# Where in an octet the decay exponents of three heads are computed, in a Mamba-2 block on one core

### Which function is being tuned?

```python
proj = jnp.einsum('bld,ed->ble', u, W_in)
...
A_log = -jax.nn.softplus(A_log)
conv = conv_b + sum((xp[:, w:w + L, :] * conv_w[:, w] for w in range(D_CONV)))
xBC = jax.nn.silu(conv)
...
A_cumsum = jnp.cumsum(A, axis=-1)
L = jnp.exp(_segsum(A))
Y_diag = jnp.einsum('bclhn,bcshn,bhcls,bcshp->bclhp', C, B, L, X)
```

### What was edited?

Before, the first slot of an octet (slot 0, 8, 16, 24) makes the exponents of two heads, slot 1 none, and every other slot one. After it, the first slot makes three and slots 1 and 2 none. In the first slot of an octet, slot 0 of the pass apart, the first head's exponents still stand ahead of the slot's projection; the second's stand right behind the projection, ahead of the products with the chunk states (`y_from_state`), and the third's behind these. ScalarE and GpSimd follow `LEAD`.

```diff
-LEAD = [3, 2, 2, 2, 2, 2, 2, 2]
+LEAD = [4, 3, 2, 2, 2, 2, 2, 2]
...
             def attend(n, i, tail=False):
 
                 ahead = ahead_of(n, i, tail)
-                if n == 0 or tail:
-                    for ii, g in ahead[:-1]:
-                        decay_exponents(ii, g)
+                for ii, g in ahead[:-1] if n == 0 or tail else ahead[1:-1]:
+                    decay_exponents(ii, g)
                 now = None if tail and n >= LAG else heads_at(n, i)
...
                     if n < XT:
                         project(i, 2 * n)
-                    if n:
-                        for ii, g in ahead_of(n, i)[:-1]:
-                            decay_exponents(ii, g)
+                    if n and len(ahead_of(n, i)) > 1:
+                        decay_exponents(*ahead_of(n, i)[0])
                     project(i, seq(n), lambda: some_states(n, i, "projecting"))
```

### Where does the old version spend its time?

One profiled execution on the slowest core, in us unless ns is written; L12 is line 12 of the kernel. 1 busy time (PEld: TensorE's weight loads), 2 busy tenths in 40 slices (PEclk: granted clock), 3 DMA queues, 4 the chain that ended last, 5 costly groups with the idle time before them and its releaser, 6 DMA issues. The chain is left out here.

```text
span 1474.8 us, 29384 instructions
## 1 busy us (share of the span) xinstructions
PE 1206.2 (82%) x10296; PEld 924.1 (63%) x10296; DVE 1064.3 (72%) x1991; ACT 778.6 (53%) x1150; POOL 406.9 (28%) x489
## 2 busy tenths in 40 slices
PE   2788888887988798878877987798789874999995
PEld 2556656665656566656655655565566553899995
DVE  6767867877787778777976796678767854566754
ACT  2465556546664665466545654565556551545542
POOL 2022112311231123112311231123112320476675
PEclk9889989999999999999999999999989976999998
DMA  6000000000000000000000000000000021021111
GB/s 204 7 2 2 16 8 17 16 17 8 16 16 17 8 16 16 17 8 16 17 16 8 16 31 2 8 16 31 2 8 16 16 87 45 22 86 43 60 54 43
DMA packets 33715, 38.76 MB, mean 26 GB/s; under 512 B 2708, under 2 KB 32180, under 8 KB 33072
## 3 DMA queue, kind: packets, MB, share of 16 engines
q1 hardware_dynamic: 33152, 35.92, 7.8%
q0 software_dynamic: 432, 1.05, 0.4%
HBM read 28.83 MB, written 9.18 MB: 26 GB/s over the span
## 5 line engine op out<-in xcount | busy, mean ns | idle before, releaser
L1164 DVE SCALAR_TENSOR_TENSOR bc<-p_proj,cw,bc 128x510 f32<-128x510 f32 (+2 forms) x768 | 566.3, 741 | 203.4 <-ACT bc L779 196.0
L950 POOL TENSOR_SCALAR_AFFINE_SELECT decay<-decay 128x512 f32<-128x512 f32 x256 | 162.5, 635 | 909.3 <-ACT decay L817 909.3
L779 ACT ACTIVATE bc<-p_proj,cb,cw 128x512 f32<-128x512 f32 x256 | 198.3, 775 | 323.7 <-PE p_proj L465 323.7
L465 PE MATMUL p_proj<-xh_hi,w_hi 128*128 128x512 f32 x544 | 257.7, 474 | 48.1 <-DVE bc L1164 31.9
L465 PE MATMUL p_proj<-xh_lo,w_hi 128*128 128x512 f32 x544 | 224.1, 412 | 0.0
L465 PE MATMUL p_proj<-xh_hi,w_lo 128*128 128x512 f32 x544 | 223.3, 410 | 0.0
L817 ACT ACTIVATE decay<-p_d 128x512 f32<-128x512 f32 x256 | 152.1, 594 | 117.0 <-PE p_d L550 116.4
L1170 DVE TENSOR_TENSOR decay<-p_g,decay 128x512 f32<-128x512 f32 x256 | 174.4, 682 | 31.6 <-PE p_g L564 14.5
L564 PEld LDWEIGHTS p_g<-bc 64*128 64x128 f32 x2048 | 131.6, 196 | 66.6 <-issue 37.8
L564 PE MATMUL p_g<-bc 64*128 64x128 f32 x2048 | 155.8, 293 | 20.5 <-DVE decay L1170 20.0
L465 PEld LDWEIGHTS p_proj<-xh_hi,w_hi 128*128 128x128 f32 x544 | 109.8, 202 | 94.3 <-DVE bc L1164 45.2
(11 more groups left out here) (156 smaller groups left out, 1947.5 us busy)
## 6 DMA issues: line engine op xcount, KB each, us to landing
x_in<-u SPq DMA_DIRECT2D x9, 512.0 KB, 3.9
bc<-w_tiles SPq DMA_DIRECT2D x4, 1088.0 KB, 12.3
z_raw<-u SPq DMA_DIRECT2D x8, 512.0 KB, 3.8
x_dram<-u_norm SPq DMA_DIRECT2D x8, 512.0 KB, 3.0
x_in<-x_dram SPq DMA_DIRECT2D x8, 512.0 KB, 3.9
x_res<-x_dram SPq DMA_DIRECT2D x8, 512.0 KB, 4.2
out<-y SPq DMA_DIRECT2D x8, 512.0 KB, 3.0
d_mov<-cs_dram SPq DMA_DIRECT2D x64, 12.0 KB
```

The source lines that it names most:

```text
L465: r = nc.tensor.matmul(out, x, y, start=(k == 0 and m == 0), stop=(last and m == 2))
L779: nc.scalar.activation(dst, p_proj[m % 2][:], ACT.Identity, bias=cb[:, m:m + 1], scale=cw[:, m, TAPS - 1:TAPS]).then_inc(s_tap3, 1)
L950: pool.affine_select(out=v, in_=v, compare_op=ALU.is_ge, fill=0.0, base=0, pattern=[[0, NBC], [1, P]], channel_multiplier=-1).then_inc(s_m ...
L1164: nc.vector.scalar_tensor_tensor(out=d3[:, :, shift:], in0=src[:, :, :SEQ - shift], scalar=cw[:, m, w:w + 1], in1=d3[:, :, shift:], op0=AL ...
```

### How long did it take before?

| | before |
|---|---|
| median of 3 runs (lowest to highest) | 1477.27 us (1473.18 to 1486.7) |
| profiled execution, its span | 1476.52 us, 1474.8 us |
| TensorE busy | 1206.2 us (82%) |
| VectorE busy | 1064.3 us (72%) |
| ScalarE busy | 778.6 us (53%) |
| GpSimd busy | 406.9 us (28%) |
| exponents into `p_d`, TensorE busy; idle before them | 105.1 us; 70.3 us, of which 49.9 us until ScalarE's exponential |
| exponentials, ScalarE busy, 256 of them | 152.1 us, 594 ns each |
| mean granted TensorE clock | 0.934 |

### Faster or slower?

Run time went up by 0.69%.

The kernel became a little slower. In 20 runs of each the median rose from 1477.76 to 1488.89 us, a ratio of 1.0069 (95% interval 1.0044 to 1.0095). Beside the experiments it was 1485.2 us against 1473.9, a ratio of 1.0098 (1.0059 to 1.0137). Ratios and intervals leave out runs more than 1.5% above the fastest of the same kernel, so they differ a little from the quotient of the medians.

What follows compares the result with a forecast made beforehand. TensorE was taken to bound most slots, ScalarE slots 1 to 3 of an octet. ScalarE's -0.3 us and TensorE's +0.3 us gave 0 to +0.3 us an octet, at most +10 us in 32: 1480 us, range 1461 to 1495.

Steps and rivals of the forecast that it cites:

- its small sum: Per octet: -0.3 us on ScalarE's path, +0.3 us on TensorE's; expected 0 to +0.3 us, at most +10 us in 32.
- the first slot delays the next projection by about 1.5 us: Octet's first slot: state products (1.09 us) follow the wait instead of hiding it, then a third head's 0.39 us.
- ScalarE gains 1.79 us in slot 10: Slot 10's table load and exponential leave the stretch ahead of slot 11's tap, 1.79 us; the load only moves behind it.
- the scores of slot 11 start 1.5 us later: TensorE, slot 11: scores move by +1.5 us, 1.17 us of wait behind them go; +0.3 us an octet.
- the prediction's rival: The +1.5 us is absorbed, as TensorE waits anyway at a pass's start; faster by over 1% had chance 0.15.
- The strongest way to the other side: The +1.5 us is absorbed, some 1 us saved in each octet, about 1446 us; faster by over 1% had chance 0.15.

Runs made afterwards that it cites:

- the wait alone: Kernel before, with the second head's exponents put ahead of the state products in an octet's first slot; 1508.3 us against 1473.9, ratio 1.0239.

### Why was the prediction right, and what it missed?

The measured outcome has one main cause: the change gives back nearly all that it wins. With the second head's exponents moved ahead of the state products and nothing else changed, the kernel took 1508.3 us against 1473.9, 34 us more (ratio 1.0239). With the exponents, exponential and mask of the head in the second SiLU slot left out from the second pass on, it took 1435.24 us, 39 us less (0.9731); as that work is done nowhere else, this is an upper bound of what clearing the slot is worth. A third head's exponents in the first slot lengthen it by another 0.3 us (4.53 us with the wait alone, 4.85 changed), an estimated 9 us in 28 octets. So 34 + 9 - 39 leaves about 4 us, less than these measurements can tell from nothing, as the intervals of the first and the last reach some 10 us to either side.

The excess of 11 us goes with TensorE's clock. With the new wait filled by matmuls of no use in passes 2 to 8 the kernel took 1471.88 us against 1474.59 before (0.9992, interval 0.996 to 1.0025), while the changed kernel took 1485.2 against 1473.9 (1.0098, 1.0059 to 1.0137), and slots 16 to 23 kept a granted clock of 1.00 in six of seven passes instead of three. With the order of before put back in these slots alone it took 1474.12 us against 1472.7 (1.002, 0.9985 to 1.0056).

Point by point:

- The prediction said 1480 us, within 1%, with a range of 1461 to 1495. Measured were 1488.89 and 1485.2 us. It had the sign of its small sum right and the size too small: at most 10 us forecast, 11 measured in either series. That the time stayed inside the range is in part luck: the clock's share, which was not foreseen, was no larger than this.
- It said that the first slot delays the next projection by about 1.5 us, as state products no longer hide the wait and a third head follows. The tap-to-tap time of slot 8 rose from 3.50 to 4.85 us, 1.35 us. Right.
- It said that ScalarE gains 1.79 us in slot 10, as a table load and an exponential leave the way of the next tap. The slot fell from 4.45 to 2.55 us, 1.90 us. Right, but not all of it counts: slot 11 grew from 4.01 to 4.55 us at full clock, since the tap behind it waits for TensorE in both kernels (1.23 and 1.24 us). The load now lies behind the tap of slot 11, and the tap of slot 12 does not wait for it. The Trainium skill (ScalarE: Activation LUTs, What ACT_TABLE_LOAD costs) gives about 1283 ns for a load; the trace agrees, 1.28 us.
- It said that on TensorE's path the scores of slot 11 start 1.5 us later, and 1.17 us of wait behind them go, +0.3 us. The scores started 12.09 us after the tap of slot 8 instead of 10.74, 1.35 later, and from them to the tap of slot 12 it took 4.83 us instead of 6.19, 1.36 less. The step is right and comes out at nothing.
- Its sum, 0 to +0.3 us an octet, holds at full clock for slots 8 to 15 (32.14 us in the fastest pass from the second on, 32.16 before) and for a pass as a whole (143.37 us, before 143.06, summed from the shortest gap of each slot). It does not for slots 16 to 23, which take 32.51 us instead of 31.93.
- The step that was mis-sized is that sum's silence on two things. One is the clock. Idle time of TensorE was counted only at its own length; in slots 16 to 23 four of seven passes have stretches at 1.2 GHz, behind waits of 1.36 and 1.75 us, and the octet takes 35.6 us instead of 32.5, on the mean 1.75 us a pass, 12 us in seven. The other is a pass's start, where the prediction's rival put the waits down as free, "TensorE waits anyway". They are not: 1.01 us of wait, then the state products at half clock, 1.97 us instead of 1.09, and the third head come ahead of the first projection, and the gap from the last tap of B or C in a pass to the first in the next grows from 14.24 to 15.83 us on the mean. The rest of a pass is 1.0 us faster in these traces, so that 2.32 us a pass are left.
- The strongest way to the other side, 1446 us by absorbed waits, did not come about: the wait, put in alone, lengthens slots 8, 16 and 24 by 1.0 us each and a pass's start by 1.25 us.

TensorE at a pass's start, from the first exponents to the first projection, kernel before:

```profile
749.67 0.39 PE L550 MATMUL p_d<-d_mov,d_stat 46*128 46x128 bf16 x4 [3.06 <-issue]
750.00 1.09 PE L640 MATMUL p_t<-bc,states 128*64 128x128 f32 x16
751.02 0.54 PE L550 MATMUL p_d<-d_mov,d_stat 46*128 46x128 bf16 x4
751.50 0.79 PE L465 MATMUL p_proj<-xh_hi,w_hi 128*128 128x512 f32 x1
```

and changed kernel, the same pass:

```profile
748.12 0.60 PE L550 MATMUL p_d<-d_mov,d_stat 46*128 46x128 bf16 x4 [2.94 <-issue]
749.74 0.60 PE L550 MATMUL p_d<-d_mov,d_stat 46*128 46x128 bf16 x4 [1.01 <-ACT decay L815]
750.27 1.97 PE L640 MATMUL p_t<-bc,states 128*64 128x128 f32 x16
752.17 0.60 PE L550 MATMUL p_d<-d_mov,d_stat 46*128 46x128 bf16 x4
752.71 0.79 PE L465 MATMUL p_proj<-xh_hi,w_hi 128*128 128x512 f32 x1
```

1.83 us from the first exponents to the projection before, 4.59 us after.

Open: why the clock falls in slot 16 in some passes and not in others with the same wait (6.10 against 7.65 us). The wait is not enough for it: with the second head's exponents moved alone, slot 16 had the same wait (1.36 to 1.42 us) and kept a granted clock of 1.00 in all seven passes. Nor is it enough that the SiLU slots are cleared: with the head of the second SiLU slot left out, slot 18 fell in three of seven passes and slot 16 in none. Only the changed kernel, which has both, lost it in slot 16, in four of seven. Open also: why slots 0 to 5 differ from pass to pass in all kernels. Undoing only the order at a pass's start was not tried.

### What carries over to other kernels?

Work with a single buffer between two engines (here `p_d`, TensorE to ScalarE and back) needs something of the first engine's own between two uses; moving a use into a slot pays only if that slot has such cover left, and two uses need two covers. Price both ends of a move in the timeline, tap to tap, before summing it over all repetitions: here the gain was at most 39 us and one part of the cost 34, and a small error in either is as large as the result. A change that gives TensorE new waits may cost more than their length, so look at the granted clock of the stretches behind it.

### What did the runs show of the hardware that was not expected?

Matmuls that compute nothing of use made the changed kernel faster: with 147 of them (seven in three slots of seven passes) it took 0.9992 of the time of the kernel before (1471.88 us against 1474.59), without them 1.0098 (1485.2 against 1473.9), and slots 16 to 23 kept a granted clock of 1.00 in six of seven passes instead of three.

The same matmuls, placed also in the first pass, ahead of the loop, took all of that away: 1.015 (1492.58 us against 1472.7). There are six more waits of 2.5 to 3.1 us with no visible cause (35.6 us in all such waits, 18.7 with the matmuls in the loop alone), each behind the first three matmuls of a loop turn. That the place of the loop's head in TensorE's program decides is an inference: the two kernels differ only by the filler in the first pass. The Trainium skill (Runtime: NRT & Kernel Launch, Instruction fetch mechanics) says that instructions come in blocks of 256 and that a taken branch can force a fetch of its target; the wait of 2.9 to 3.5 us at the head of six loop turns, in the kernel before and in the changed one, would fit that, but no trace here shows a fetch. It calls the crossing from one block to the next mostly hidden; the second wait here would be one that is not.
